# Row maxima of a banded attention: the negated maximum and its two bf16 parts made by tensor_reduce alone

### Which function is being tuned?

```python
scores = jnp.einsum('bhqd,bhkd->bhqk', Q, K) * scale
c2p = jnp.take_along_axis(c2p, rel_pos[None, None, :, :], axis=-1)
p2c = jnp.swapaxes(jnp.take_along_axis(p2c, p2c_pos[None, None, :, :], axis=-1), -1, -2)
scores = scores + c2p + p2c
probs = jax.nn.softmax(scores, axis=-1)
ctx = jnp.einsum('bhqk,bhkd->bhqd', probs, V)
```

### What was edited?

The buffer `zero` goes away, and `mx` gets a second column for each tile. The maximum of `st` is taken twice, once into `mx` and once negated and rounded to bf16 into the first part. That part is copied to the second column of `mx` by a tensor_reduce over an axis of one element, and the second part is the negated sum of the two columns. The sum of both parts is a tensor_reduce over a rearranged view. The waits on the transposed parts of the unit before now stand ahead of the first of these operations.

```diff
-        mx = sb("mx", [P, NT])
-        zero = sb("zero", [P, NT])
+        mx = sb("mx", [P, NT, 2])
...
             nc.vector.memset(mparts[:], 0.0).then_inc(m_step, 1)
-            nc.vector.memset(zero[:], 0.0).then_inc(m_step, 1)
-            v.wait_ge(m_step, 2)
-            steps = [2]
+            v.wait_ge(m_step, 1)
+            steps = [1]
...
                     v.wait_ge(far_done, NT * (s + 1))
-                    m_wait(nc.vector.tensor_reduce(mx[:], st[:], AX_X, ALU.max))
                     if s >= 1:
                         v.wait_ge(mT_done, s)
                         v.wait_ge(m_done, s)
-                    m_wait(nc.vector.scalar_tensor_tensor(out=mparts[:, 0, :], in0=mx[:], scalar=-1.0, in1=zero[:],
-                                                          op0=ALU.mult, op1=ALU.add))
-                    nc.vector.scalar_tensor_tensor(out=mparts[:, 1, :], in0=mx[:], scalar=-1.0, in1=mparts[:, 0, :],
-                                                   op0=ALU.mult, op1=ALU.subtract).then_inc(m_done, 1)
+                    nc.vector.tensor_reduce(mx[:, :, 0], st[:], AX_X, ALU.max)
+                    m_wait(nc.vector.tensor_reduce(mparts[:, 0, :], st[:], AX_X, ALU.max, negate=True))
+                    m_wait(nc.vector.tensor_reduce(mx[:, :, 1], mparts[:, 0, :].unsqueeze(2), AX_X, ALU.max))
+                    with nc.allow_low_precision(reason="second part of the maximum"):
+                        nc.vector.tensor_reduce(mparts[:, 1, :], mx[:], AX_X, ALU.add, negate=True).then_inc(m_done, 1)
                     v.wait_ge(m_done, s + 1)
                     if s >= 1:
                         v.wait_ge(sub_act, (NT - ON_DVE) * s)
 
-                    nc.vector.tensor_tensor(m_hat[:], mparts[:, 0, :], mparts[:, 1, :], ALU.add).then_inc(m_hat_done, 1)
+                    nc.vector.tensor_reduce(m_hat[:], mparts[:, 0:2, :].rearrange("p a t -> p t a"), AX_X, ALU.add).then_inc(m_hat_done, 1)
```

### Where does the old version spend its time?

The page is one execution under the profiler, slowest core; times in us unless marked ns, Lnnn a source line. Parts: engine busy times, 40 slices in busy tenths (PEclk is TensorE's granted clock), DMA queues, the critical chain, the costliest instruction groups (busy, mean ns, idle before and its releaser), DMA issues. The chain is left out here.

```text
span 805.4 us, 17662 instructions
## 1 busy us (share of the span) xinstructions
PE 731.3 (91%) x5701; PEld 503.2 (62%) x5701; DVE 617.6 (77%) x1549; ACT 514.7 (64%) x970; POOL 401.4 (50%) x684
## 2 busy tenths in 40 slices
PE   5437799999999999999999999999877879999995
PEld 3235466666666666666666666666435658988884
DVE  4835798899989998999899889989806575565565
ACT  4621377777777777777777777776663753445563
POOL 8346657765776577657766776672201820000004
PEclk9759799999999999999999999999997889999999
DMA  6568778777867887788688777875006000000001
GB/s 186 149 195 259 229 227 268 219 216 244 254 205 221 231 260 206 226 247 244 200 233 248 239 204 231 250 231 167 1 1 166 3 1 2 1 1 1 1 1 52
DMA packets 166857, 131.27 MB, mean 163 GB/s; under 512 B 13408, under 2 KB 156384, under 8 KB 166768
## 3 DMA queue, kind: packets, MB, share of 16 engines
q1 hardware_dynamic: 165936, 129.68, 54.2%
q0 software_dynamic: 256, 0.33, 0.2%
q10 hardware_dynamic: 576, 0.13, 0.1%
HBM read 89.02 MB, written 40.83 MB: 161 GB/s over the span
## 5 line engine op out<-in xcount | busy, mean ns | idle before, releaser
L842 ACT ACTIVATE probs<-tps 128x512 f32<-128x512 f32 x512 | 278.4, 597 | 118.3 <-PE tps L740 97.3
L925 DVE TENSOR_REDUCE st<-nat 128x1 f32<-128x640 f32 (+1 forms) x256 | 217.9, 851 | 0.0
L657 POOL TENSOR_SCALAR fix<-cmask,raw 128x128 f32<-128x128 f32 x248 | 95.4, 403 | 159.0 <-ACT raw L864 159.0
L921 DVE CUSTOM_DVE_ANT_0 near<-nat,skew 128x384 f32<-128x384 f32 (+1 forms) x256 | 132.4, 517 | 53.8 <-PE nat L705 31.1
L692 PE MATMUL nat<-kst,qst 126*128 126x192 bf16 (+7 forms) x1056 | 156.0, 271 | 10.3 <-DMA pskew<-skew_ring 7.0
L661 POOL TENSOR_TENSOR raw<-raw,fix 128x1024 f32<-128x1024 f32 x62 | 146.6, 2364 | 5.2
L733 PE MATMUL tps<-qst,kst 128*128 128x512 bf16 (+3 forms) x512 | 140.2, 306 | 1.6 <-ACT probs L842 0.9
L776 PE MATMUL pv<-probs,vst 128*32 128x512 f32 x1024 | 137.3, 608 | 0.8 <-ACT probs L842 0.8
L740 PE MATMUL tps<-ident,near 128*128 128x128 f32 x704 | 129.0, 275 | 0.0
L692 PEld LDWEIGHTS nat<-kst,qst 126*128 126x128 bf16 x1056 | 78.9, 97 | 67.8 <-issue 38.2
L1417 DVE SCALAR_TENSOR_TENSOR hg<-pf,b,h3b 128x512 f32<-128x512 f32 x64 | 47.7, 747 | 65.4 <-ACT h3b L1298 60.1
(11 more groups left out here) (190 smaller groups left out, 1024.0 us busy)
## 6 DMA issues: line engine op xcount, KB each, us to landing
skew_ring<-raw SPq DMA_DIRECT2D x64, 512.0 KB, 4.1
skew<-skew_ring SPq DMA_DIRECT2D x32, 1024.0 KB, 6.4
pskew<-skew_ring SPq DMA_DIRECT2D x64, 512.0 KB, 6.0
kst<-kparts SPq DMA_DIRECT2D x32, 96.0 KB
skew_ring<-zeros SPq DMA_DIRECT2D x1, 2048.0 KB
kst<-kparts SPq DMA_DIRECT2D x32, 64.0 KB
qparts<-probs SPq DMA_DIRECT2D x6, 256.0 KB, 3.2
kparts<-probs SPq DMA_DIRECT2D x6, 256.0 KB, 4.2
```

Source lines behind the costliest of these rows:

```text
L657: last = nc.gpsimd.tensor_scalar(fix[:, t, :], mask[:], r[:, kind, t, col:col + 1], 0.0, ALU.mult, ALU.add)
L842: nc.scalar.activation(probs[:, n, :], tps[n % 2][:], ACT.Exp, scale=SCALE).then_inc(exp_done, 1)
L921: nc.vector.tensor_tensor_reduce(out=near[u % 2][:, t, x0:x1], in0=nat[t % 2][:, 0:hi - lo], in1=skew[u % 2][:, t, x0:x1], scale=1.0, scal ...
L925: nc.vector.reduce_max(st[:, t, 1:2], nat[t % 2][:, hi - lo:T], AX_X).then_inc(far_done, 1)
```

### How long did it take before?

| | value |
|---|---|
| median of 3 runs | 804.41 us (804.16 to 806.56) |
| profiled execution, its own time | 807.13 us |
| its span | 805.4 us |
| TensorE busy | 731.3 us (91%) |
| TensorE weight loads | 503.2 us (62%) |
| VectorE busy | 617.6 us (77%) |
| ScalarE busy | 514.7 us (64%) |
| GpSimd busy | 401.4 us (50%) |
| mean granted TensorE clock | 0.956 |

### What was expected?

The prediction took TensorE to set the pace in the steady attention slots. Its one term, 0.2 us a slot over about 30 slots, or 6 us, led to a forecast of 798.5 us, range 795.5 to 802.5.

### What happened to the run time?

Change in run time: -0.54%.

| | before | after |
|---|---|---|
| median | 805.20 us (803.07 to 808.34, 20 runs) | 801.04 us (798.16 to 804.15, 20 runs) |
| ratio | | 0.9946, 95% interval 0.9933 to 0.9960 |
| profiled span | 805.4 us | 801.8 us |
| VectorE busy | 617.6 us | 584.7 us |
| GpSimd busy | 401.4 us | 394.9 us |

A forecast was written before the change was run, and what follows sets the result against it.

The forecast's parts named there:

- one term: Steady attention slots: TensorE's load of the parts could start 0.2 us sooner, over about 30 slots 6 us, everything behind shifting along.
- the 1.53 us: First scalar_tensor_tensor on the parts: 1.36 us of its 1.53 us was read as held back by GpSimd's tensor_tensor.
- The reduces are not held: VectorE's new reduces inside GpSimd's operation: about 0.17 us each, parts ready at about 307.3 us instead of 308.56 us.
- the rival by which the new reduces would be held: A new bf16 reduce is held by GpSimd: 0.2 us more lost in 30 slots, about 810.5 us; chance of slower 0.05.
- TensorE's wait for the parts: At the parts' transpose: only this wait reaches the end; VectorE's some 1.1 us a slot mostly becomes idle time.
- The bound of 9.4 us: Whole trace: TensorE's wait for the parts, 9.4 us in 27 times, one of 2.4 us, bounds the gain above.

### Why was the prediction right, but for one term?

The prediction gave 798.5 us with a range of 795.5 to 802.5 us, a gain of 5.9 us; the kernel took 801.04 us, a gain of 4.3 us by the ratio. The main cause of the gain is that TensorE no longer waits for the two bf16 parts of the maximum in each attention slot, and they came late because a GpSimd operation held VectorE's first operation on them, 1.53 us instead of 0.17 us. A steady slot went from 16.03 to 15.87 us; the 27 slots from the third transpose of the parts to the thirtieth took 549.03 - 116.40 = 432.6 us before and 546.39 - 117.81 = 428.6 us after. These 4.0 us are nearly all of the 4.3 us that the ratio of 0.9946 gives. The two profiled spans differ by less, 3.6 us, as the profiled execution after reached its third transpose 1.4 us later (117.81 and 116.40 us). That isn't due to the new reduces by themselves: two other kernels, with the same reduces and one more behind them, reached it at 115.4 and 115.5 us.

- **What the 1.53 us were.** The prediction read them as 0.17 us of work and 1.36 us of hold by GpSimd's tensor_tensor, since both ended together. Right: with six short operations in its place (the correction of the tables left out) and VectorE's code untouched, the scalar_tensor_tensor took 0.28 us and the kernel 0.9951 of before. With only the first part made by a reduce, the hold moved to the second part, 1.03 us long, again up to GpSimd's end within 0.02 us. The Trainium skill, "SBUF — State Buffer", section "Who interferes with whom", says that a VectorE instruction with two SBUF inputs contends with a GpSimd instruction that reads SBUF, as its second input comes through the shared read interface. The traces agree: 1.53 us instead of 0.17 us against GpSimd's tensor_tensor.
- **The reduces are not held.** It was expected from one reduce inside GpSimd's operation. Right: the new ones behind it, two with bf16 output and two with bf16 input, took 0.16 to 0.17 us inside it. The same section of the Trainium skill says that `tensor_reduce` never contends on trn2; the trace agrees. So the rival by which the new reduces would be held and the kernel slower did not come about.
- **Where the gain reaches the end.** The prediction put it into TensorE's wait for the parts and not into VectorE's shorter work. Right: with a reduce of 1.34 us put behind the parts, VectorE was nearly as late as before, but the slot stayed at 15.87 us and the kernel at 0.9958 of before. With the same reduce ahead of them, the wait came back, the slot took 16.11 us and the kernel 1.0078 of before. In both kernels, as before and after the change, the time of a slot outside the stretch from the matmul ahead of the transpose to the refill of the exponentials' buffer is 15.35 us.
- **The size of the term: the step that missed.** The prediction took 0.2 us a slot over about 30 slots, 6 us, and held that everything behind shifts with TensorE. What came of it is 0.15 us in each of 27 slots. The transpose did start 0.21 us sooner against the matmul ahead of it (0.11 us, before 0.32 us). But two matmul groups later TensorE now waits for a buffer that ScalarE's exponentials have not left (their end at 308.65 us, the load at 308.69 us), and 0.05 us are given back: from the transpose to that matmul it is 0.41 us, before 0.36 us. The net is 0.16 us in the slot shown, 0.15 us in the mean of the 27. The trace of the kernel before had what was needed to see it: the exponentials began at 307.68 us for 1.08 us and ended at 308.76 us, and the matmul that fills their buffer again started at 308.98 us. With the 0.04 to 0.05 us that now pass from their end to that matmul, it could have started at 308.81 us, 0.17 us sooner, and not 0.21 us.
- **The bound of 9.4 us.** The view of waits charged 9.4 us to the parts, and the gain stayed below it, as said. But 2.4 us of it was the last unit, where no other work hides the chain and the wait is still there, and each steady entry of 0.28 us was idle time of the weight loads, of which only 0.16 us came back in the spacing of the matmuls. The last unit gave back nothing: its interval took 16.02 us before and 16.08 us after.

VectorE's freed time was real (its busy time fell from 617.6 to 584.7 us, about 1 us for each of 32 units) and went into idle time. Its room has an end, though: with a still longer pause behind the early parts, so that its next tile began 0.60 us behind TensorE's matmul instead of 0.44 us as before, TensorE started a later score tile 0.40 us behind the group ahead of it instead of 0.22 us, just after VectorE had freed the buffer, and the kernel took 1.0061 of before.

### What carries over to other kernels?

When a tiny VectorE operation with two inputs takes far longer than its twin, compare its end with the end of the GpSimd operation under way; if they agree, a form with one input (here tensor_reduce) takes the hold away, and shorter GpSimd operations shorten it (here to 0.11 to 0.14 us). Price the gain at the engine that sets the pace, by the start-to-start distance of its instructions around the wait and not by the length of the held operation: here 1.36 us of hold were worth 0.16 us a slot. Then look at the next buffer that this engine needs and when its owner leaves it, for the slack there caps what is given back.

### What was not expected of the hardware?

A row of short GpSimd operations holds VectorE as well, but only to the end of the one under way: with six tensor_scalar, 0.35 us apart, in place of one tensor_tensor of 2.36 us, VectorE's three two-input operations took 0.28, 0.31 and 0.31 us instead of 0.17 us, each ending within 0.03 us of the end of a GpSimd operation. VectorE got its turn between two of them each time. So GpSimd's tensor_scalar, with one tensor input and a scalar for each partition, holds VectorE too, for its own short time.
